# SP's order of ramp and slopes, and the first group's quads in projection blocks 3 to 7

**Trace summary.** How to read it: one execution, slowest core, us unless ns; L and a number is a source line. 1 busy time by engine, 2 the same in 40 slices (tenths; PEclk the granted TensorE clock), 3 DMA queues, 4 the chain that set the end, 5 groups by cost and what they waited for, 6 DMA issues and landing times. The chain is left out here.

```text
span 1666.1 us, 26400 instructions
## 1 busy us (share of the span) xinstructions
PE 1582.9 (95%) x9888; PEld 1042.0 (63%) x9888; DVE 1089.7 (65%) x2176; ACT 890.7 (53%) x1168; POOL 344.3 (21%) x225
## 2 busy tenths in 40 slices
PE   5798999899999999999999869999999979999997
PEld 4575545454454554545545348888888867888886
DVE  5576899599898989989899263444444234334443
ACT  3334676467766667676676863443434443334332
POOL 2111397891845420030000000000000000000000
PEclk9898999699999999999999989999999989999999
DMA  5322606316143060511500051112111334221121
GB/s 162 103 75 59 113 28 124 62 40 97 53 74 63 15 97 2 83 16 27 72 2 1 27 151 76 76 76 76 57 69 63 127 103 163 76 76 76 76 76 39
DMA packets 56545, 118.55 MB, mean 71 GB/s; under 512 B 7968, under 2 KB 40608, under 8 KB 50224
## 3 DMA queue, kind: packets, MB, share of 16 engines
q1 hardware_dynamic: 51120, 97.58, 24.0%
q0 software_dynamic: 5328, 19.66, 3.8%
HBM read 60.85 MB, written 30.75 MB: 55 GB/s over the span
## 5 line engine op out<-in xcount | busy, mean ns | idle before, releaser
L303 DVE TENSOR_REDUCE part_max<-ring 128x1 f32<-128x512 f32 (+3 forms) x1280 | 697.2, 602 | 112.9 <-PE ring L286 84.0
L817 ACT ACTIVATE att_probs<-att_ps_s 128x1024 f32<-128x1024 f32 (+3 forms) x640 | 544.5, 895 | 261.0 <-PE att_ps_s L866 132.9
L283 PE MATMUL ring<-ks,qs 56*128 56x512 f32 (+3 forms) x640 | 223.1, 459 | 21.1 <-DMA qs<-kq_early 8.7
L283 PE MATMUL ring<-att_ks,att_qs 56*128 56x512 f32 (+3 forms) x640 | 221.2, 444 | 1.5 <-issue 1.1
L1008 PE MATMUL fout_ps<-fout_ah,fout_h2h 128*128 128x512 f32 x512 | 200.9, 392 | 9.0 <-DVE fout_al L1356 8.8
L1008 PE MATMUL fin_ps<-fin_hh,fin_h1h 128*128 128x512 f32 x512 | 201.5, 394 | 2.9 <-DVE fin_hl L1186 2.9
L1008 PE MATMUL fout_ps<-fout_al,fout_h2h 128*128 128x512 f32 x512 | 200.3, 391 | 0.0
L1008 PE MATMUL fin_ps<-fin_hl,fin_h1h 128*128 128x512 f32 x512 | 200.3, 391 | 0.0
L283 PEld LDWEIGHTS ring<-ks,qs 56*128 56x128 f32 x640 | 95.0, 191 | 164.6 <-DVE part_max L303 101.8
L283 PEld LDWEIGHTS ring<-att_ks,att_qs 56*128 56x128 f32 x640 | 93.3, 183 | 146.9 <-DVE part_max L303 126.7
L863 PE MATMUL att_ps_s<-att_qs,att_ks 58*128 58x512 f32 (+3 forms) x640 | 161.1, 410 | 3.8 <-ACT att_probs L817 2.8
(11 more groups left out here) (143 smaller groups left out, 2357.7 us busy)
## 6 DMA issues: line engine op xcount, KB each, us to landing
h<-fin_ho SPq DMA_DIRECT2D x16, 1024.0 KB, 3.9
att<-h SPq DMA_DIRECT2D x8, 2048.0 KB, 8.9
xs<-in_x SPq DMA_DIRECT2D x9, 512.0 KB, 4.3
vs<-qkv_vt POOLq DMA_DIRECT2D x8, 544.0 KB, 3.8
att_ks<-xo_xn SPq DMA_DIRECT2D x32, 128.0 KB
raw<-in_h POOLq DMA_DIRECT2D x8, 512.0 KB, 4.8
raw<-in_h2w POOLq DMA_DIRECT2D x8, 512.0 KB, 4.0
x<-xo_xn SPq DMA_DIRECT2D x8, 512.0 KB, 4.8
```

Of the source, the lines that this page charges most:

```text
L283: last = nc.tensor.matmul(bank[:, 0:w], env["qs"][n % 2][p][rows, t * P:(t + 1) * P], env["ks"][n % 2][p][rows, c * TB:c * TB + w], start= ...
L303: nc.vector.reduce_max(part_max[:, h, t, c:c + 1], env["ring"][at % RING][:, 0:max_width(t, c)], axis=AX.X).then_inc(env["ring_used"], 1)
L817: nc.scalar.activation(probs[k % P_SLOTS][:, 2 * p:2 * p + 2, skip:TB], ps_s[p][:, :, skip:TB], ACT.Exp).then_inc(exp_done, 1)
```

**Starting point.**

| what | value |
|---|---|
| median of 3 runs | 1667.49 us |
| the profiled execution's own time, its span | 1667.91 us, 1666.1 us |
| mean granted clock of PE | 0.973 |
| PE busy | 1582.9 us (95%) |
| DVE busy | 1089.7 us (65%) |
| ACT busy | 890.7 us (53%) |
| POOL busy | 344.3 us (21%) |
| reduction of a ring bank (L303), all 1280 | 697.2 us busy |
| PE busy from 40 to 50 us | 2.23 us of 10 |

**Task.**

```python
# x: (2, 2048, 256) f32, 16 heads of 16
def attn(x, W_kqv, m):
    k, q, v = split(x @ W_kqv, 3)
    rel = arange(S)[None, :] - arange(S)[:, None]
    score = einsum('bqhd,bkhd->bhqk', q, k) / sqrt(256) + m * rel     # one slope m per head
    attn = softmax(where(causal, score, -inf))
    return einsum('bhqk,bkhd->bqhd', attn, v).reshape(B, S, D)
def ffn(x):
    h = silu((x @ w1) * s1) * ((x @ w2) * s2)                         # 256 -> 1024
    h = gelu((h @ h1) * t1); h = gelu((h @ h2) * t2)                  # 1024 -> 1024
    return (h @ w3) * s3                                              # 1024 -> 256
x = x + layernorm(attn(layernorm(x), W_kqv, m))
out = x + layernorm(ffn(layernorm(x)))
```

**Patch.** SP sends the ramp's rows as soon as the ramp has landed in DRAM, before it waits for the slopes. DVE makes the slopes before the first block's low parts, where it made them after the second block was normalised. The first 20 quads are dealt four to a block in blocks 3 to 7, over six places of each block instead of eight, and block 2 has none. The fill of the tail of the first value tile moves to the start of the projections, and PE waits for that of the second only at group 1's first values.

```diff
--- before.py
+++ after.py
@@ -242,8 +242,8 @@
 
 
 SCHEDULE = numbered(attention_schedule())
-EARLY = {2: (0, 3), 3: (3, 6), 4: (6, 9), 5: (9, 12), 6: (12, 16), 7: (16, LEAD)}
-SEGMENTS = 4 * DC
+EARLY = {3: (0, 4), 4: (4, 8), 5: (8, 12), 6: (12, 16), 7: (16, LEAD)}
+SEGMENTS = 2 * DC + 2
 
 
 def quad_start(q):
@@ -412,11 +412,10 @@
             sp.dma_start(m_col[:, :], m.rearrange("h a b -> h (a b)").unsqueeze(1).broadcast_to([H, 8, 1])).then_inc(w_in, 16)
             sp.dma_start(rank_raw[:, :, :], env["rank_in"]).then_inc(rank_in, 16)
             sp.dma_start(env["ramp"], env["ramp_in"]).then_inc(ramp_in, 16)
+            sp.wait_ge(ramp_in, 16)
+            load_ramp(sp, env, 0)
             sp.wait_ge(m_done, 5)
             sp.dma_start(slopes.rearrange("h r s -> (h r) s"), m_wide[:, :, :].rearrange("p i q -> p (i q)").bitcast(F32)).then_inc(m_out, 16)
-
-            sp.wait_ge(ramp_in, 16)
-            load_ramp(sp, env, 0)
             sp.wait_ge(m_out, 16)
             load_slopes(sp, env, 0, 0, env["first_slopes"])
             for g in range(QB):
@@ -468,7 +467,8 @@
             for u in range(2):
                 last = nc.vector.memset(vt[u][:, :, :, :, HD:HD + 1], 1.0)
             for n in range(2):
-                last = nc.vector.memset(env["neg_max"][n][:, GH:, :], 0.0)
+                nc.vector.memset(env["neg_max"][n][:, GH:, :], 0.0)
+            last = nc.vector.memset(env["vg"][0][:, ST * GH * VW:], 0.0)
             last.then_inc(v_ones, 1)
 
             def find_stats(g):
@@ -515,13 +515,6 @@
             dve.wait_ge(w_hi_done, 1)
             nc.vector.tensor_tensor(w_lo[:, :, :], w_raw[:, :, :], w_hi[:, :, :].bitcast(F32), ALU.subtract).then_inc(w_lo_done, 1)
             normalise(0)
-            for c in range(DC):
-                x_lo(0, c)
-            find_stats(1)
-            normalise(1)
-            dve.wait_ge(rank_in, 16)
-            nc.vector.tensor_copy(env["rank"][:, :, :], rank_raw[:, :, :]).then_inc(rank_done, 1)
-
             nc.vector.tensor_copy(m_hi[:, :], m_col[:, :]).then_inc(m_done, 1)
             dve.wait_ge(m_done, 1)
             nc.vector.tensor_tensor(m_lo[:, :], m_col[:, :], m_hi[:, :].bitcast(F32), ALU.subtract).then_inc(m_done, 1)
@@ -531,6 +524,12 @@
             nc.vector.scalar_tensor_tensor(m_b[:, :], sel[:, QB:2 * QB], m_lo[:, :], m_a[:, :], ALU.mult, ALU.add).then_inc(m_done, 1)
             dve.wait_ge(m_done, 4)
             nc.vector.tensor_copy(m_wide[:, :, :], m_b[:, :].unsqueeze(2).broadcast_to([P, QB, TB])).then_inc(m_done, 1)
+            for c in range(DC):
+                x_lo(0, c)
+            find_stats(1)
+            normalise(1)
+            dve.wait_ge(rank_in, 16)
+            nc.vector.tensor_copy(env["rank"][:, :, :], rank_raw[:, :, :]).then_inc(rank_done, 1)
             for g in range(BLOCKS):
                 if 0 < g <= QB:
                     split_first(g - 1)
@@ -542,14 +541,12 @@
                 early(g, 3)
                 if g + 2 < BLOCKS:
                     normalise(g + 2)
+                if g + 1 < BLOCKS:
+                    x_lo(g + 1, 0)
                 early(g, 4)
                 if g + 1 < BLOCKS:
-                    x_lo(g + 1, 0)
+                    x_lo(g + 1, 1)
                 early(g, 5)
-                early(g, 6)
-                if g + 1 < BLOCKS:
-                    x_lo(g + 1, 1)
-                early(g, 7)
 
         @block.scalar
         def _(act):
@@ -664,14 +661,12 @@
                     early(g, c)
                 if g + 1 < BLOCKS:
                     turn(g + 1, 0)
+                values(g, 0)
                 early(g, 4)
-                values(g, 0)
-                early(g, 5)
                 if g + 1 < BLOCKS:
                     turn(g + 1, 1)
-                early(g, 6)
                 values(g, 1)
-                early(g, 7)
+                early(g, 5)
 
 
 def placed(n):
@@ -823,10 +818,7 @@
         @block.vector
         def _(dve):
 
-            for u in range(2):
-                last = nc.vector.memset(vg[u][:, ST * GH * VW:], 0.0)
-            last.then_inc(tail_set, 1)
-
+            nc.vector.memset(vg[1][:, ST * GH * VW:], 0.0).then_inc(tail_set, 1)
             for what, n, arg, at, order, ends in SCHEDULE[FIRST_STEP:]:
                 if what == "prepare":
                     dve.wait_ge(checked, CHECK_STEPS * CHECKED_PIECES + 1)
@@ -879,7 +871,6 @@
                                             probs[k % P_SLOTS][:, h, skip:TB], start=(j == 0), stop=(j == NT * (i + 1) - 1))
                 last.then_inc(pv_done, 1)
 
-            pe.wait_ge(tail_set, 1)
             begun = 1
             for what, n, arg, at, _, _ in SCHEDULE[FIRST_STEP:]:
                 if what == "max":
@@ -910,6 +901,8 @@
                 if what == "values":
                     if n == 0:
                         pe.wait_ge(loaded[0], placed(0))
+                    if n == len(STEPS):
+                        pe.wait_ge(tail_set, 1)
                     values(n)
```

**Estimate beforehand.** PE sets the pace except where it waits. Gains of 8.7 + 1.3 + 1.1 less 1 us of stalls make 10 us, giving 1657.5 us, between 1654.0 and 1661.5; chance of faster 0.93.

**Effect.** Faster: a run takes 1.2% less time than it did.

The changed kernel takes 1646.12 us, the median of 4 runs (1642.29 to 1649.72), against 1666.24 us for the kernel before: a ratio of 0.9881, interval 0.9852 to 0.991, or 20 us. The profiled execution took 1644.98 us and its span is 1643.2 us; before, the span was 1666.1.

The account below looks back on a forecast made before the run.

Parts of the forecast that it names:

- the wait of 8.73 us: Block 2's first unit on PE waits 8.73 us for block 0's placed rows; the change takes this away, worth 8.7 us.
- the sends as a small help: SP, with slopes made earlier, begins placing block 0's rows near 31 us instead of 32.75; rows land near 49.
- the 1.1 us for block 1: Block 1's 1.32 us wait for a low part, behind DVE's slope work, moves to a DVE gap: 1.1 us gained.
- the granted clock: After block 2's wait the clock is 0.74, priced at about 1.3 us for block 2's first matmuls; the change regains it.
- Block 1's rows: Block 4 waits for these rows, which SP places just in time; part of the feared outcome of 1668 us or more.
- The 20 quads cost PE the same: Projection blocks: PE's work for the 20 quads is unchanged by dealing them into other blocks and places.
- 4.3 us for the twelve units moved out of block 2: Block 2's twelve units took some 4.3 us of PE and come back in blocks 3 to 7.
- 1 us for stalls on the banks: Blocks 3 to 7: 1 us added where three units stand together and DVE is at its statistics.
- only shift: Attention stage: nothing there waits for a fixed moment, so it starts earlier without changing its own length.
- The feared other side: Denser quads make PE wait for DVE over 2 us in each of five blocks; 1668 us or a little more.

**Why the gain was twice the forecast.**

The main cause of the measured time is twofold. PE no longer stands still in block 2 for the rows of the key and query tiles, which DMAs place; and the 20 quads cost it less time in 30 places than in 48. (A unit is one piece of scores on PE, reduced by DVE from one of three PSUM banks; four units are a quad. A place is a point at which PE leaves its projection matmuls to work off units.) The first is worth about 10 us with the slow clock behind it, the second about 6 to 7 us, and block 1's earlier start 1.1 us. The forecast had the first and the last.

Right was that the wait of 8.73 us goes. The forecast had block 3 start near 49.6 us and its first unit near 51; they start at 49.46 and 50.95, without a wait. It put this down to block 2 having no quads, with the sends as a small help. With slopes made and ramp and slopes sent earlier, but the quads left where they were, the kernel still waited 7.89 us and attention began 1.5 us earlier. With the quads alone dealt to blocks 3 to 7 in six places, the wait was 0.62 us and attention began 15.2 us earlier, of 17.45 for both.

Right was the 1.1 us for block 1, which stood behind the slope work on DVE: it starts at 29.64 instead of 30.72. Right was the granted clock: 0.74 in the stretch from 50 to 60 us before, 1.00 after. Block 1's rows, which the forecast feared would come too late for block 4, were late by 0.90 us.

The step that failed is the work of the quads itself: "The 20 quads cost PE the same", with 4.3 us for the twelve units moved out of block 2 and 1 us for stalls on the banks added to the later blocks. From the start of block 3 to the last units the forecast had 77.6 us. Before it was 72.2, and after it is 120.08 - 49.46 = 70.6, with twelve units more. PE pays by the place at which it leaves its projections: 0.53 us with one unit or with two, since two run side by side on different halves of PE's rows (0.51 us for two, 0.49 for one, but 0.73 for two on the same half), and 0.75 with three. By these medians 0.31 us of each place is the interruption alone. Before, 17 of the 48 places held a single unit; now 22 of 30 hold three. With places that stand back to back counted once, that is 46 interruptions before and 30 now; the sixteen fewer are worth about 5 us at that price, an estimate. Two places back to back in block 7 (four units for three banks) cost 1.80 us a run, some 1 us of it beyond the price of its turns, and the change does away with both such runs.

Two kernels show this apart from the rest. Six places instead of eight in the kernel before, with nothing else changed, brought attention 7.8 us forward (1 us of it a shorter wait, which differs as much between two executions of the kernel before). Eight places in the changed kernel put it 4.9 us back (1 us of it present before the first unit).

The other 3 us of the miss lie outside the projections, and no run gives them to the change. The forecast had attention "only shift", and over two profiles of each kernel it does: 1523.2 and 1516.4 us from attention's first unit to the end before, 1517.7 and 1519.1 after. What differs is how long PE runs at the lower clock after its waits, and that varies between executions of one kernel. Single executions of the kernel before lie between 1654 and 1676 us. The first four runs of the changed kernel, with their 20 us, came out on the good side by chance (their interval runs from 15 to 25 us of gain): six further runs have a median of 1650.22 us against 1665.18 beside them, 15 us of gain. All ten have a median of 1648.5, and 62 of the kernel before 1665.6: 17 us, which agrees with the 16.2 and 17.5 us that the two pairs of profiles give for the projections. Why the clock came back sooner in some executions stays open.

The feared other side, DVE holding PE up by over 2 us in each of five denser blocks, came in small: block 5 takes 14.88 us where block 3, with as many units, takes 13.91. In block 5 one place of two units cost 1.22 us instead of 0.53, with DVE at its statistics. The 1 us that the forecast set aside for such stalls is not what it missed by.

**What to carry to other kernels.**

Work that is threaded through another engine program's gaps should be priced by the interruption as well as by the piece: measure from the last matmul before it to the first after it. Break in seldom, with as many pieces at a time as there are free banks, and put neighbours on different halves of the array. And before putting an expected gain to one part of a compound change, look at which transfer lands last: here sending earlier brought 1.5 us, and moving the consumer one block later brought the wait from 8.7 down to 0.6 without it.

**What the runs showed of the hardware.**

Two 512-wide units on different halves of PE's rows took 0.51 us together, one alone 0.49, two on the same half 0.73. At the edge of a place the first weight load began 0.36 to 0.37 us after the last one's end and no sooner than its own matmul, at 112.43 also on the way back to the projections. SP needed 16 us for the 24 issues of one block's rows, 0.67 us each, at 32 KB each. In the kernel before the last of them was issued by 49.46 us, and the first unit could start at 50.96, so SP's issuing, and not the transfer, took most of the time until the rows were there.

A straight line through 108 executions of the six kernels, each about its own kernel's mean, gives some 12 to 13 us more for 0.01 less of mean granted clock.
